# Gate of a two-layer kernel: routing scores by TensorE from signs of turned rows, gamma and beta looked up with the tile, first attention loads and softmax sums moved to earlier stages

### What does this kernel compute?

```python
xn = _layernorm(x, axis=-1)
s = _L0_attn_ref(xn, ...)            # 16 heads of 16, causal softmax
g = _silu(_L0_ffn_ref(xn, ...))      # a second causal softmax attention, own weights
x = x + s * g
xn = _layernorm(x, axis=-1)
s = _L1_attn_ref(xn, ...)            # segmented recurrent memory, 16 heads of 128
g = _silu(_L1_ffn_ref(xn, ...))
x = x + s * g

# in _L1_ffn_ref: 64 tiles of 4 dimensions each, 8 clusters of 8 tiles, GRID = 16
xf = (x - mu) * jax.lax.rsqrt(var + LN_EPS) * ln_gamma + ln_beta
input_sigs = jnp.sign(xf)
cluster_scores = input_sigs @ cluster_sigs.T
best_cluster = jnp.argmax(cluster_scores, axis=-1)
tile_scores = input_sigs @ tile_sigs.T
tile_idx = jnp.argmax(jnp.where(in_cluster, tile_scores, -jnp.inf), axis=-1)
x_slice = jnp.take_along_axis(xf, DIMS[tile_idx], axis=1)     # 4 numbers of a row
tile_min, tile_max = ...                                      # over all rows of a tile
b, s = spline_bases[...], spline_slopes[...]                  # looked up by tile and cell
```

### Which lines change?

The first eight units of attention are loaded by the store queue during projection (after batches 3 to 6), and VectorE writes the mask and the constant key rows at the end of projection. The softmax sums of batches 0 to 6 are inverted inside attend, one batch at a time, and stored; the gate inverts only those of the last batch, and issues the loads of its first batch first. GpSimd no longer applies gamma and beta to whole rows. TensorE turns the scaled rows; ScalarE takes the sign of gamma times them plus beta, as bfloat16; and TensorE multiplies the signs by a matrix of tile and cluster members, with a row of ranks for ties. Gamma and beta of the chosen tile come with the spline table's lookup and are applied to 16 numbers of a partition. The lookup of a batch moves one step of the loop earlier, and the order of the work on each engine changes.

```diff
+    def load(self, sp, u):
+        at, slot = u // 2, u % self.NSLOT
+        q, k = self.parts_dram[2 * (u % 2)], self.parts_dram[2 * (u % 2) + 1]
+        heads = slice(at * GH, (at + 1) * GH)
+        row = 0
+        for m in (NPART, NPART - 1, NPART - 2):
+            sp.dma_start(self.qs[slot][row:row + m * HD, :, :],
+                         q[0:m, :, heads, :].rearrange("a d h n -> (a d) h n")).then_inc(self.loaded[slot], 16)
+            one = NPART - m
+            sp.dma_start(self.ks[slot][row:row + m * HD, :, :].rearrange("p h n -> p (h n)"),
+                         k[one:one + 1, :, heads, :].rearrange("a d h n -> a d (h n)").broadcast_to([m, HD, GH * S])).then_inc(self.loaded[slot], 16)
+            row += m * HD
+        sp.dma_start(self.vs[slot][:, :, :, :].rearrange("p k h c -> p (k h c)"), self.v_dram[u % 2][at, :, :]).then_inc(self.loaded[slot], 16)
...
+                if b in EARLY:
+                    for tensor in range(4):
+                        sp.wait_ge(stored[tensor], 16 * NPART * NHALF)
+                    for kind in (ATTN, FFN):
+                        sp.wait_ge(v_stored[kind], 16)
+                    for u in EARLY[b]:
+                        units.load(sp, u)
...
+            nc.vector.memset(units.behind[:, 0:S - P], 0.0)
+            nc.vector.tensor_copy(units.behind[:, S - P:S], cst[:, slice(*col["mask_qk"])])
+            for n in range(units.NSLOT):
+                last = nc.vector.tensor_copy(
+                    units.ks[n][STACK:STACK + MROWS, :, :],
+                    cst[STACK:STACK + MROWS, slice(*col["own_max"])].unsqueeze(2).broadcast_to([MROWS, GH, S]))
+            last.then_inc(behind_set, 1)
+            dve.wait_ge(behind_set, 1)
...
-            for u in range(NSLOT):
-                load(u)
-            for u in range(NU - NSLOT):
+            def load_sums(b):
+                for n in range(NOUT):
+                    sp.wait_ge(o_stored[n], GH * 16 * (PER // NOUT) * (b + 1))
+                if b:
+                    sp.wait_ge(inverse_out, 32 * b)
+                for kind in (ATTN, FFN):
+                    sp.dma_start(sums[:, kind, :], sums_of(o_dram, kind, b)).then_inc(sums_in, 16)
+
+            def store_inverse(b):
+                sp.wait_ge(inverted, b + 1)
+                for kind in (ATTN, FFN):
+                    sp.dma_start(inverse_of(inv_dram, kind, b), sums[:, kind, :]).then_inc(inverse_out, 16)
+
+            for u in range(NU):
                 sp.wait_ge(pv_ready, u + 1)
-                load(u + NSLOT)
+                if u + NSLOT < NU:
+                    units.load(sp, u + NSLOT)
+                if u >= SUMS_AT and (u - SUMS_AT) % PER == 0 and (u - SUMS_AT) // PER < B - 1:
+                    load_sums((u - SUMS_AT) // PER)
+                if u >= INVERSE_AT and (u - INVERSE_AT) % PER == 0 and (u - INVERSE_AT) // PER < B - 1:
+                    store_inverse((u - INVERSE_AT) // PER)
...
+                if u >= INVERT_AT and (u - INVERT_AT) % PER == 0:
+                    dve.wait_ge(sums_in, 32 * ((u - INVERT_AT) // PER + 1))
+                    nc.vector.reciprocal(sums[:, :, :], sums[:, :, :]).then_inc(inverted, 1)
...
+            load_x(0)
+            load(0)
             for kind in (ATTN, FFN):
-                sp.dma_start(all_sums[:, kind, :], o_dram[kind][:, HD:HD + 1, :].rearrange("h a n -> h (a n)")).then_inc(sums_in, 16)
+                sp.dma_start(last_sums[:, kind, :], sums_of(o_dram, kind, B - 1)).then_inc(sums_in, 16)
             for at, name in ((0, "bases"), (SLICE * GRID, "slopes")):
...
+            load_x(1)
+            load(1)
+            sp.wait_ge(inverted, 1)
             for kind in (ATTN, FFN):
-                sp.wait_ge(inverted, kind + 1)
-                sp.dma_start(inv_dram[kind], all_sums[:, kind, :]).then_inc(inverse_out, 16)
-            sp.wait_ge(inverse_out, 32)
...
+            def scale(b, kind):
+                pool.wait_ge(loaded[b % PAR][kind], 16 * N_LOAD * (b // PAR + 1))
+                nc.gpsimd.tensor_tensor(oT[b % PAR][kind][:, :, :], oT[b % PAR][kind][:, :, :],
+                                        sums[b % PAR][kind][:, :, :], ALU.mult).then_inc(scaled, 1)
...
-                y = xf[b % PAR]
-                pool.wait_ge(xf_scaled, b + 1)
-                nc.gpsimd.tensor_tensor(y[:, :, :], y[:, :, :], gamma[:, :].unsqueeze(1).broadcast_to([P, NBLK, HID]), ALU.mult).then_inc(pool_step, 1)
-                pool.wait_ge(pool_step, 5 * b + 5)
-                nc.gpsimd.tensor_tensor(y[:, :, :], y[:, :, :], beta[:, :].unsqueeze(1).broadcast_to([P, NBLK, HID]), ALU.add).then_inc(xf_ready, 1)
...
+                if b + PAR < B:
+                    scale(b + PAR, FFN)
+                if b:
                     inv_std(b - 1, 1)
-                    affine(b - 1)
+                    shift_of(b - 1)
+                if b + PAR < B:
+                    scale(b + PAR, ATTN)
...
             def turn_x(b):
                 pe.wait_ge(xn_ready, b + 1)
-                if b >= 3:
-                    pe.wait_ge(look_ready, b - 2)
+                if b:
+                    pe.wait_ge(look_ready, b)
...
+            def turn_z(b):
+                pe.wait_ge(xf_scaled, b + 1)
+                for c in range(KC):
+                    for k in range(NBLK):
+                        last = nc.tensor.transpose(ps[:, 6 + c, k * P:(k + 1) * P], xf[b % PAR][:, k, c * P:(c + 1) * P], ident)
+                last.then_inc(z_psum, 1)
+
+            def score(b):
+                pe.wait_ge(member_ready, 2)
+                pe.wait_ge(sign_ready, b + 1)
+                for k in range(NBLK):
+                    for c in range(KC):
+                        nc.tensor.matmul(scores[:, k, :], sgT[b % PAR][:, c, k * P:(k + 1) * P], member[:, c, :], start=(c == 0), stop=False)
+                    last = nc.tensor.matmul(scores[:, k, :], one_row[:, :], rank[:, :], start=False, stop=True)
+                last.then_inc(score_ready, 1)
...
+            project_ffn(0)
+            project_attn(0)
+            for b in range(B + 2):
+                if b + 1 < B:
+                    project_ffn(b + 1)
+                if b >= 2:
+                    lookup(b - 2)
                 if 1 <= b <= B:
                     turn_x(b - 1)
-                if b >= 3:
-                    if b - 3:
-                        pe.wait_ge(look_ready, b - 3)
-                    lookup(b - 3)
+                if b + 1 < B:
+                    project_attn(b + 1)
+                if 1 <= b <= B:
+                    turn_z(b - 1)
+                    score(b - 1)
...
+            def take_signs(b):
+                act.wait_ge(norm_in, 16 * N_NORM)
+                act.wait_ge(z_psum, b + 1)
+                if b >= PAR:
+                    act.wait_ge(score_ready, b - 1)
+                for c in range(KC):
+                    last = nc.scalar.activation(sgT[b % PAR][:, c, :], ps[:, 6 + c, :], ACT.Sign, bias=beta[:, c:c + 1], scale=gamma[:, c:c + 1])
+                last.then_inc(sign_ready, 1)
...
+            sigmoid(0)
+            for b in range(B + 2):
+                if b >= 2:
+                    take_lookup(b - 2)
+                if b + 1 < B:
+                    sigmoid(b + 1)
                 if 1 <= b <= B:
                     take_hi(b - 1)
                     scale_again(b - 1)
-                if b >= 3:
-                    take_lookup(b - 3)
-                if 1 <= b <= B:
-                    act.wait_ge(xf_ready, b)
-                    nc.scalar.activation(sg[(b - 1) % PAR][:, :, :], xf[(b - 1) % PAR][:, :, :], ACT.Sign).then_inc(sign_ready, 1)
+                    take_signs(b - 1)
...
-            def route(b, between):
-                q = b % PAR
-                a, hot, sl = sg[q], pack[q][:, 0:NT], pack[q][:, PACK - NBLK * SLICE:PACK]
-                dve.wait_ge(sign_ready, b + 1)
-                dve.wait_ge(want_in, 16)
-                dve.wait_ge(norm_in, 48)
-                link(nc.vector.tensor_tensor(a[:, :, :], a[:, :, :], want[:, :].unsqueeze(1).broadcast_to([P, NBLK, HID]), ALU.mult))
-                link(nc.vector.tensor_reduce(ts[:, :], a[:, :, :].rearrange("p k (t j) -> p (k t) j", j=SLICE), AXX, ALU.add))
-                link(nc.vector.tensor_reduce(cs[:, :], ts[:, :].rearrange("p (c t) -> p c t", t=PER_CLUSTER), AXX, ALU.add))
-                link(nc.vector.scalar_tensor_tensor(cs[:, :], cs[:, :], float(NCLUSTER), cst2[:, slice(*cst_cols2["cluster"])], ALU.mult, ALU.subtract))
...
+            def choose(b):
+                dve.wait_ge(score_ready, b + 1)
+                clusters = scores[:, :, NTILE:NSCORE]
+                tiles = scores[:, :, 0:NTILE].rearrange("p k (c t) -> p k c t", t=PER_CLUSTER)
+                link(nc.vector.tensor_reduce(top[:, :], clusters, AXX, ALU.max))
+                link(nc.vector.tensor_tensor(ch[:, :, :], clusters, top[:, :].unsqueeze(2).broadcast_to([P, NBLK, NCLUSTER]), ALU.is_equal))
```

(114 more changed lines are left out.)

158 lines of the change are left out of this document (77 added, 81 removed).

### What did one profiled run look like?

How to read it: one execution, slowest core, us unless ns; L and a number is a source line. 1 busy time by engine, 2 the same in 40 slices (tenths; PEclk the granted TensorE clock), 3 DMA queues, 4 the chain that set the end, 5 groups by cost and what they waited for, 6 DMA issues and landing times.

```text
span 2850.0 us, 49701 instructions
## 1 busy us (share of the span) xinstructions
PE 2476.8 (87%) x17540; PEld 1870.9 (66%) x17540; DVE 2002.2 (70%) x6400; ACT 1584.8 (56%) x2869; POOL 784.9 (28%) x891
## 2 busy tenths in 40 slices
PE   4895899999999344379999999999999999999998
PEld 2442344333433233267888889999999999999997
DVE  3433777777776178968889887767777777777675
ACT  2553677777777121245565565555555555555563
POOL 4776365422111365311111111111111111111111
PEclk9987899999999766589999999999999999999999
DMA  2565455544331454241111311011110102010100
GB/s 80 173 192 164 152 185 187 175 126 111 108 107 41 150 202 159 89 139 37 66 42 58 110 36 53 23 39 32 64 37 22 42 22 85 22 40 23 40 12 10
DMA packets 138309, 246.18 MB, mean 86 GB/s; under 512 B 24272, under 2 KB 97488, under 8 KB 132944
## 3 DMA queue, kind: packets, MB, share of 16 engines
q1 hardware_dynamic: 124112, 215.18, 23.2%
q0 software_dynamic: 13952, 27.82, 3.2%
HBM read 158.42 MB, written 84.49 MB: 85 GB/s over the span
## 4 chain that ended last, share of the span: by engine, by line
PE 46%; DVE 7%; ACT 2%; issue 2%; DMA 0%; POOL 0%; SPq 0%; DVEq 0%; POOLq 0%
PE ps L1456 10%; PE ps L1549 7%; PE ps L1532 6%; PE ps L1520 6%; PE ps L1442 5%; PE ps L1509 4%; PE ps L1491 2%; PE ps L1478 2%; PE ps L1539 2%; PE ps L1500 2%; DVE m_delta L1784 1%; DVE m_mem L1793 1%; ACT m_eq L1632 0%; DVE m_sk L1739 0%; DVE m_rowmax L1748 0%
## 5 line engine op out<-in xcount | busy, mean ns | idle before, releaser
L801 DVE CUSTOM_DVE_ANT_0 a_masked<-ps,a_behind 128x128 bf16<-128x128 f32 (+3 forms) x1024 | 446.6, 487 | 139.9 <-PE ps L687 138.2
L1456 PE MATMUL ps<-m_xT,m_wqk 128*128 128x512 f32 x1536 | 421.5, 410 | 12.2 <-DVE m_own L1958 10.4
L773 ACT ACTIVATE a_p<-ps 128x1024 f32<-128x1024 f32 (+2 forms) x384 | 337.9, 881 | 150.2 <-PE ps L712 148.4
L1408 POOL TENSOR_TENSOR m_pr<-m_near,m_prec 128x512 f32<-128x512 f32 x128 | 133.5, 1043 | 806.5 <-DVE m_prec L1758 806.5
L1660 ACT ACTIVATE m_am<-ps,m_rd 64x128 f32<-64x128 f32 x896 | 262.5, 356 | 91.3 <-DVE m_rd L1779 88.7
L1456 PEld LDWEIGHTS ps<-m_xT,m_wqk 128*128 128x128 f32 x1536 | 271.4, 190 | 59.0 <-DVE m_own L1958 10.7
L687 PE MATMUL ps<-a_k,a_q 96*128 96x128 bf16 (+3 forms) x1024 | 232.8, 309 | 80.0 <-DVE a_rowmax L801 46.7
L1532 PEld LDWEIGHTS ps<-m_delta,m_kn 128*128 128x128 f32 x1792 | 236.1, 191 | 40.9 <-DVE m_delta L1784 12.7
L1532 PE MATMUL ps<-m_delta,m_kn 128*128 128x129 f32 x1792 | 241.8, 277 | 16.8 <-ACT m_am L1660 12.9
L1793 DVE TENSOR_TENSOR m_mem<-m_mem,ps 128x258 f32<-128x258 f32 x448 | 183.9, 422 | 96.9 <-PE ps L1532 90.9
L1520 PE MATMUL ps<-m_mem,m_sg 128*128 128x129 f32 x1792 | 240.0, 276 | 12.7 <-DVE m_mem L1793 12.5
(11 more groups left out here) (242 smaller groups left out, 4604.5 us busy)
## 6 DMA issues: line engine op xcount, KB each, us to landing
m_xT<-xt_dram SPq DMA_DIRECT2D x32, 1024.0 KB, 4.8
parts<-p_part SPq DMA_DIRECT2D x192, 128.0 KB, 2.4
a_q<-parts SPq DMA_DIRECT2D x64, 192.0 KB
a_k<-parts SPq DMA_DIRECT2D x64, 192.0 KB
values<-p_v SPq DMA_DIRECT2D x16, 544.0 KB, 4.0
a_v<-values SPq DMA_DIRECT2D x64, 136.0 KB
outs<-a_o POOLq DMA_DIRECT2D x256, 34.0 KB, 2.2
a_q<-parts SPq DMA_DIRECT2D x64, 128.0 KB
```

Source lines behind the costliest of these rows:

```text
L773: nc.scalar.activation(pt[u % 2][:, h0:h0 + n, START[k]:START[k + 1]], src, ACT.Exp, scale=float(HD) ** -0.5).then_inc(exp_done, 1)
L801: last = nc.vector.tensor_tensor_reduce(masked[:, to:to + wide], ps[:, 4 + at % 2, h * wide:(h + 1) * wide], behind[:, S - wide:S], 1.0, - ...
L1456: last = nc.tensor.matmul(ps[:, bank, :], weights, x, start=(c == 0 and n == 0), stop=(c == KC - 1 and n == 2))
```

### How long did it take before?

| | us |
|---|---|
| median of 3 runs (lowest to highest) | 2852.03 (2851.67 to 2853.09) |
| the profiled execution | 2851.84 |
| its span | 2850.0 |
| TensorE busy (matmul) | 2476.8 (87%) |
| VectorE busy | 2002.2 (70%) |
| ScalarE busy | 1584.8 (56%) |
| GpSimd busy | 784.9 (28%) |

### What was expected?

VectorE sets the gate's old pace; the new period was taken as bounded by the chain lookup, turn, projection. Sum: 2852 - 12 (border) + 5 (reciprocals) - 17 (gate's start) - 42 (periods) - 12 (end) = 2774 us, range 2748 to 2806.

### Faster or slower?

The kernel now needs 1.1% less time.

The changed kernel took 2821.05 us (median of 4 runs, 2818.29 to 2825.01), the kernel before 2852.56 beside it: a ratio of 0.9885 [0.9872, 0.9897], 1.15% faster, and 47 us more than the predicted 2774. The profiled execution took 2823.49 us.

| stage | before, us | after, us | difference | predicted |
|---|---|---|---|---|
| start to the first score of attend | 281.8 | 297.9 | +16.1 | -12 |
| first score to the gate's block | 660.8 | 674.2 | +13.4 | +5 |
| gate's block to its second gating | 38.9 | 41.1 | +2.2 | -17 |
| six periods, second to eighth gating | 172.8 | 124.4 | -48.3 | -42 |
| eighth gating to the next block | 66.0 | 53.2 | -12.8 | -12 |

A forecast was written before the change was run, and what follows sets the result against it.

The forecast's parts named there:

- 7 us of gain in these stages: Projection and attention together: 12 us won at the border between them, less 5 us for the reciprocals added to attention.
- The gate's period falls from 28.2 to an estimated 21 us: Gate's steady part: VectorE loses the sign product and slow masking beside GpSimd; seven us saved over six periods, 42 us.
- the chain of lookup, turning and projection: Gate's steady part: this chain was taken to bound the new period, estimated at 21 us.
- A shorter end, 12 us: End of the gate, after its six periods: 12 us less, given beside the 42 us of the periods.
- The gate's start 17 us earlier: Gate's start: without the large reciprocal and its memory round trip, first scaling awaits one batch of loads, about 17 us earlier.
- The gap at the border closes, 12 us gained: Projection to attention: early loads and key rows nearly close a 14.6 us gap before the first score; 12 us taken.
- Seven reciprocals cost 5 to 6 us in attend: Attention on VectorE: seven reciprocals of 128 numbers, about 0.8 us each, 5 to 6 us if its chain has no slack.
- The way to a slower kernel that the prediction named, 2865 us: Early loads delay projection's stores and tighter order puts lookup, turn, projection in series: about 2865 us; slower given 0.03.

### Why was the prediction right in direction and wrong in size?

The main cause of the measured gain is the new gate. With the old gate put back behind the changed projection and attention, the kernel took 2882.68 us against 2821.05: the new gate, which leaves most of the inversion of the softmax sums to attention, is worth 61.6 us (by the traces it takes 218.7 us instead of 277.5). The change is only 31.5 us faster than the kernel before because what it moved into the two earlier stages costs 29.1 us there (2882.68 against 2853.60). There the forecast of 2774 us failed most: it had counted on 7 us of gain in these stages. A second miss is the gate's start, 19 us later than forecast; the gate's periods took 6 us of that back.

- *The gate's period falls from 28.2 to an estimated 21 us.* Right. It fell to 20.24. The gatings two to eight together took 124.4 us instead of 172.8, 48.3 less against 42 forecast. The reason holds: VectorE set the pace, and its busy time in the gate fell from 199.1 to 146.5 us. Part of that, as read from the traces, is time that VectorE had lost beside GpSimd: the masking product fell from 3.25 to 1.19 us at unchanged width, and the small step behind it, which turns the mask into a penalty, from 2.32 to 1.22. No run tried that alone. Two terms that the forecast didn't have nearly cancel, which is luck: the normalising rose from 1.38 to 3.34 us, and the wait before it fell from 2.31 to 0.65, though the forecast had read VectorE as almost without idle time. The period wasn't bounded by the chain of lookup, turning and projection, as the forecast thought, but by VectorE, busy for 19.0 of the 20.24 us.
- *A shorter end, 12 us.* The number is right, 12.8; the forecast gave no working for it.
- *The gate's start 17 us earlier.* Wrong: the second gating came 41.1 us after the block's start instead of 38.9. The step that failed is "the first scaling then hangs on one batch of loads alone: about 17 us earlier". The first scaling gained 9.3 us (11.7 us after the block's start instead of 21). But the batch's second scaling waited 6.09 us for its loads, which had been issued with the first's; the loads of the second batch were issued behind a dozen small loads of tables and sums in the same queue, its scaling waited 9.23 us for them, and the gain was gone. This is read from the trace, not tried.
- *The gap at the border closes, 12 us gained.* Wrong: 16.1 us lost, the largest miss (28 us). The step that failed is that the early loads cost the queue little ("I take 12 us, since the projection's store queue now carries the loads too"). The gap did close. But projection ended 31 us later, and TensorE stood as long as before (30.25 us against 30.94). After four of the batches 14 loads stand in a row in the queue, 8.5 to 9.8 us of issue, ahead of the next batch's 24 stores, and some stores behind them were slow to be issued too (up to 6.2 us for one, 1.4 at most before). The buffers that these stores empty are single, so ScalarE waited 26.6 us for them in all, and GpSimd behind it. The last 14 loads also stand ahead of the last batch's stores, which the stage has to wait for when nothing computes any more. With the loads put back into attention, GpSimd's last operation of projection ended 13.9 us sooner and the stage 23 us sooner, so some 9 us are of this second kind. With the same loads spread one by one between the stores the kernel took 2799.43 us, 21.6 less, and the first score came at 274.2 us instead of 297.9. So it was the loads' place in a row in the queue, not their bytes. With the loads back in attention the kernel took 2831.27 us all the same, because attention then stalled 18 us at the first reciprocal, whose sums came late in a queue without lead. Even without the loads, projection ends nearly 8 us later than before the change. By the traces 5.0 us of that came up while VectorE cast the constant key rows beside GpSimd's last operations: the casts take 2.5 us each instead of 1.16, and GpSimd's operations 3.10 instead of 2.12. That part was not tried alone, and the cause of the other 2.8 us is open.
- *Seven reciprocals cost 5 to 6 us in attend.* Too little: attention grew by 13.4. The step that failed is the price of "about 0.8" for each, which is the instruction alone. The instruction took 0.95 us, near the estimate, but the unit that held it and the next one lost 2.4 us together, at six of the seven. The direct delay is 0.8; the other 1.6, as read from the trace, are TensorE's: it stood 1.24 us instead of 0.43, the granted clock then went from 1.00 to 0.50 (2.4 to 1.2 GHz) for over 3 us, and a group of eight matmuls took 1.76 instead of 1.05 us. The forecast has no term for the clock. With the reciprocal moved inside the unit, to a place where VectorE otherwise waits for scores, the units took 9.94 us again, the clock stayed at 1.00 and the kernel took 2810.53 us.
- *The way to a slower kernel that the prediction named, 2865 us:* stores delayed in their queue, together with a gate whose lookup, turning and projection stand in series. The first half happened, the second didn't, and so it took back half of the gate's gain instead of all.

With the loads spread between the stores and the reciprocal inside its unit, both together, the kernel took 2782.89 us, inside the forecast range of 2748 to 2806. That is 38.2 us below the change as it was, of the 47 that the prediction missed.

### What carries over to other kernels?

Work that is moved "to where there is room" has to be costed in the queue and on the engine that it is moved to: look which stores stand behind the moved loads, whether the buffers that they empty are single, and which engine works beside the moved instruction. A small instruction in a tight loop of two engines can cost nothing at a place where its engine waits for the other, and more than its length at the place where the other waits for it; here the same 0.95 us cost 0 or 2.4. When a gain comes out at half its size, put back the part that gained and see what the rest costs alone: here it was 61.6 won and 29.1 lost.

### What did the runs show of the hardware?

TensorE's clock fell after one short stall in a dense loop: 1.24 us without work, where 0.43 us at the same place of the units before the change had left it at 1.00, were followed by over 3 us at 0.50, and cost 1.6 us on top of the stall's delay of 0.8. The Trainium skill, "TensorE: Matmul & The Clock Gate", section "Part 1: The HAM clock gate", describes the clock as held down by default and let up by activity; this trace agrees, with 0.50 behind the stall and 1.00 again in the window from 462 us, with TensorE busy throughout between.

Two operations of VectorE and GpSimd slowed each other here: the 12x2048 casts took 2.5 us instead of 1.16 beside GpSimd, and GpSimd's 128x1024 operation 3.10 us instead of 2.12 beside them. The Trainium skill, "SBUF — State Buffer", section "Who interferes with whom", names these two engines as the pair that contends, through a port that they share; the trace agrees, with the four durations above.

The queue issued its transfers in the order of the program, and what stood behind a block of them waited for the issue of the whole block: 14 loads in a row, 8.5 to 9.8 us of issue at each of four places and up to 6.2 us for one store behind them, cost 26.6 us of ScalarE's waiting, and the same loads between pairs of stores none.
